# An adapter block feeding an LSTM: the next block's fp32 matmuls as one 128-column tile instead of four 32-column tiles

## The diff under test

One helper issues each fp32 product of the next block as one matmul on all 128 columns, instead of four on 32 columns each with a `tile_position`. All callers (`u`, `mid`, `v`, `x1`, `wx`) change with it; slots, waits and signals stay as they are.

```diff
             def by_columns(dst, weights, rhs, start, stop):
 
-                for g in range(NG):
-                    cols = slice(GROUP * g, GROUP * g + GROUP)
-                    last = nc_mm(dst[cols], weights[:, cols], rhs, start=start, stop=stop, tile_position=(0, GROUP * g))
-                return last
+                return nc_mm(dst, weights, rhs, start=start, stop=stop)
```

## The computation

```
# x (8, 512, 512) fp32: batch, time, features; RANK = 8
# layer 0: LayerNorm -> MLP of cond gives a1, b1, a2, b2 (512 x 8 for each batch)
u   = einsum('btd,bdr->btr', x, a2)
mid = gelu(x @ base_down + einsum('btr,blr->btl', u, b2))
v   = einsum('blr,btl->btr', b1, mid)
x1  = x + x + mid @ base_up.T + einsum('bkr,btr->btk', a1, v)
# layer 1: LSTM over 512 steps, h0 = cond
xW  = x1 @ Wx + b
for t in range(512):
    i, f, o, g = split(xW[:, t] + h @ Wh)      # sigmoid, sigmoid, sigmoid, tanh
    c = f * c + i * g
    h = o * tanh(c)
    out[:, t] = x1[:, t] + h
```

## Where the time went without the edit

| what | before |
|---|---|
| time, median of 3 runs | 2510.31 us (2506.6 to 2512.61) |
| profiled execution, its own time | 2508.11 us |
| its span | 2506.3 us |
| PE (matmul) busy | 2350.2 us (94%), 78753 records |
| PEld (weight load) busy | 2089.3 us (83%) |
| DVE (VectorE) busy | 1868.9 us (75%) |
| ACT (ScalarE) busy | 499.9 us (20%) |
| mean granted TensorE clock | 0.987 of full |

### Profiler output for the unedited kernel

How to read it: one execution, slowest core, us unless ns; L and a number is a source line. 1 busy time by engine, 2 the same in 40 slices (tenths; PEclk the granted TensorE clock), 3 DMA queues, 4 the chain that set the end, 5 groups by cost and what they waited for, 6 DMA issues and landing times.

```text
span 2506.3 us, 168661 instructions
## 1 busy us (share of the span) xinstructions
PE 2350.2 (94%) x78753; PEld 2089.3 (83%) x78753; DVE 1868.9 (75%) x8102; ACT 499.9 (20%) x2178; POOL 36.7 (1%) x20
## 2 busy tenths in 40 slices
PE   4699999999999999999999999999999999999997
PEld 2388888888888888888888888888888888888886
DVE  3167777777778777777777777777777777777776
ACT  2211211212121122121121221212211111222111
POOL 3200000000000000000000000000000000000000
PEclk8799999999999999999999999999999999999999
DMA  9900000000000000000000000000000000000000
GB/s 378 356 9 13 13 5 12 13 13 13 13 11 7 13 13 13 13 13 9 8 13 13 13 13 13 7 11 13 13 13 13 11 7 13 13 13 13 9 8 7
DMA packets 30629, 72.88 MB, mean 29 GB/s; under 512 B 10756, under 2 KB 10976, under 8 KB 28904
## 3 DMA queue, kind: packets, MB, share of 16 engines
q1 hardware_dynamic: 25176, 51.18, 6.1%
q10 hardware_dynamic: 4496, 10.65, 1.1%
q0 software_dynamic: 256, 0.26, 0.0%
HBM read 53.67 MB, written 8.39 MB: 25 GB/s over the span
## 4 chain that ended last, share of the span: by engine, by line
PE 74%; DVE 20%; DMA 2%; issue 2%; POOL 1%; ACT 1%; ACTq 0%; DVEq 0%
PE ps_rec L523 57%; PE ps_prep L442 8%; PE ps_y L442 7%; DVE xw L696 6%; DVE ps_ada L701 4%; DVE w_sb L708 3%; DVE h_sb L723 2%; DVE gates L713 2%; DMA xw<-in_L_cond_Wh_dram 2%; DVE h_sb L718 1%; DVE h_sb L727 1%; PE ps_ada L442 1%; DMA w_sb<-in_L_cond_W_dram 1%; PE ps_ada L504 1%; POOL xw L290 0%
## 5 line engine op out<-in xcount | busy, mean ns | idle before, releaser
L523 PE MATMUL ps_rec<-wh_parts,h_sb 128*32 128x256 bf16 x49152 | 1449.8, 273 | 91.9 <-DVE h_sb L727 85.7
L523 PEld LDWEIGHTS ps_rec<-wh_parts,h_sb 128*32 128x32 bf16 x49152 | 1225.2, 97 | 301.0 <-DVE h_sb L727 218.3
L696 DVE STREAM_TRANSPOSE xw<-ps_rec 128x256 f32<-128x256 f32 x1024 | 469.2, 458 | 304.2 <-PE ps_rec L523 275.6
L442 PE MATMUL ps_prep<-pool_region,wx_sb 128*32 128x128 f32 x16384 | 502.4, 273 | 1.0 <-issue 0.7
L358 ACT ACTIVATE gates<-ps_ada 128x64 f32<-128x64 f32 x1024 | 229.2, 224 | 1369.0 <-DVE ps_ada L701 1350.7
L442 PEld LDWEIGHTS ps_prep<-pool_region,wx_sb 128*32 128x32 f32 x16384 | 453.4, 110 | 5.2 <-issue 3.6
L701 DVE TENSOR_REDUCE ps_ada<-xw 128x64 f32<-128x256 f32 x1024 | 435.2, 425 | 17.6
L361 ACT ACTIVATE ps_turn<-gates 128x16 f32<-128x16 f32 x1024 | 191.8, 187 | 531.3 <-DVE gates L713 531.3
L718 DVE SCALAR_TENSOR_TENSOR h_sb<-gates,ps_turn 128x16 f32<-128x16 f32 x1024 | 188.6, 184 | 129.5 <-ACT ps_turn L361 129.5
L723 DVE TENSOR_TENSOR h_sb<-h_sb 128x16 f32<-128x16 f32 x1024 | 199.6, 195 | 35.5
L727 DVE TENSOR_TENSOR h_sb<-h_sb 128x16 f32<-128x16 f32 x1024 | 192.2, 188 | 17.4
(11 more groups left out here) (90 smaller groups left out, 608.8 us busy)
## 6 DMA issues: line engine op xcount, KB each, us to landing
w_sb<-in_L_cond_W_dram SPq DMA_DIRECT2D x16, 2048.0 KB, 23.2
out_dram<-w_sb SPq DMA_DIRECT2D x256, 32.0 KB, 2.3
x_sb<-in_x_dram SPq DMA_DIRECT2D x248, 32.0 KB, 2.5
xw<-in_L_cond_Wh_dram ACTq DMA_DIRECT2D x4, 1024.0 KB, 13.4
wx_sb<-in_L_cond_Wx_dram ACTq DMA_DIRECT2D x4, 1024.0 KB, 12.4
pool_region<-in_L_cond_W_dram SPq DMA_DIRECT2D x1, 1024.0 KB, 6.4
wx_sb<-in_L_cond_base_up_dram ACTq DMA_DIRECT2D x1, 1024.0 KB, 27.1
down_sb<-in_L_cond_base_down_dram ACTq DMA_DIRECT2D x1, 1024.0 KB, 22.7
```

Of the source, the lines that this page charges most:

```text
L442: last = nc_mm(dst[cols], weights[:, cols], rhs, start=start, stop=stop, tile_position=(0, GROUP * g))
L523: last = nc_mm(ps_rec[nh][GROUP * j:GROUP * j + GROUP, 0:GATES * HU], h_bits[:, c, :, 1], rhs[:, :, u0:u0 + HU], start=(first and w == 0), ...
L696: nc.vector.transpose(xw[par][:, nh, :, :, s:s + LEAD], ps_rec[nh][:, 0:GATES * HU]).then_inc(turn_done[nh], 1)
```

## A guess before measuring

The prediction took a step as a loop between TensorE and VectorE's chain, nearly tied in slots of eight. Its sum was 2510 + 32 - 4 = 2538 us; it predicted 2537 us, range 2509 to 2556.

## Timing with the edit

New time over old: 1.0089, so slower.

The changed kernel takes 2529.54 us (median of 4 runs, 2525.77 to 2534.09) against 2508.45 us before (4 runs): ratio 1.0089, 95% interval 1.0075 to 1.0102. It is slower, by about 21 us. The profiled executions span 2506.3 us before and 2524.0 after, at a granted TensorE clock of 0.987 and 0.991 of full, so the clock isn't where the time went.

The account below looks back on a forecast made before the run.

Parts of the forecast that it names:

- fewer instructions would not stream faster: Slot of eight fp32 matmuls: 16 whole-array records stream in about 1.86 us, against 1.76 us for the 64 tiled ones.
- 0.1 us of dearer streaming: Weight loads in a slot of eight: 16 records on the whole array cost 0.1 us more than 64 in tiles.
- the changes of shape are the larger cost: Between 32-column tiles and the whole array, loads pause 0.20 us going in and 0.17 us going back.
- VectorE's last operation: In a step with eight fp32 matmuls before the change: ends at 1006.87 us; the recurrent loads resume at 1006.92.
- the forecast step of 4.77 us: Step with eight fp32 matmuls: 2.54 + 0.20 + 1.86 + 0.17 = 4.77 us against 4.60, so 0.17 more.
- only the slots of eight pay: 186 steps with eight lose 0.17 us each, 32 us; seven stays under VectorE's chain at 4.55; five and six about even.
- The step with the transposes of the output: Steps with a flip: about even, no cost counted, since a flip already pays the pauses.
- fewer instructions would give 4 us back: TensorE issues a quarter of these instructions; its issue waits of 4.3 and 3.6 us may shrink, 4 us taken off.
- The prediction's way to the other side: Closer whole-array records, return pause hidden: eights stay at 4.60 us, 8 us of issue waits go, 2502 us; faster 0.11.

## Looking back

### Why the prediction was right, and where its sizes were off

**The main cause.** The loop of a step is the recurrent product on TensorE, then VectorE's and ScalarE's chain to the next hidden state; the next block's fp32 products fill TensorE meanwhile. With four tiles their shape is that of the recurrent product, and the loads follow each other without a gap. As one matmul on the whole array they change the shape of the array twice in every step: the loads pause 0.22 us going in and 0.12 us coming back. In a slot of eight products TensorE's order then takes 4.72 us where VectorE's chain takes 4.59, so the 186 steps with eight (six of 16, in 31 blocks) run 0.13 us longer, some 24 us in all. Before, 11 of these steps ran over 0.08 us beyond the median of their slot, after, none, so their intervals together grew by 21.2 us only, and the kernel by 21 us, to 2529.54. Four runs show it: with tiles kept in the slots of eight alone, and the whole array in all others, the kernel took 2505.61 us (ratio to before 1.0001); with one product fewer in each such slot, all of them on the whole array, 2505.83 us; with one product in the middle of each such slot put back on tiles, so that the shape changes four times in place of twice, 2589.42 us. And with only the last product of each such slot on the whole array, and tiles elsewhere, it took 2520.27 us, with a step of 4.68: one changed product brings most of the cost of eight.

**That fewer instructions would not stream faster: right.** An eighth product adds 0.22 us of loads in either shape: 1.76 against 1.54 us for seven in tiles, 1.86 against 1.64 us on the whole array. What the prediction called 0.1 us of dearer streaming is real in size but lies at the end: the last load is 192 ns long in place of 110, once per slot. The Trainium skill's page "TensorEngine Tiling (Array Packing)", under "Key Properties", has that different tiles can execute weight loads and matmuls in parallel. The trace agrees in that tile loads of 110 ns start 0.026 us apart, (1.76 - 0.11) / 63; whole-array loads overlap too, though less (192 ns, 0.11 apart).

**That the changes of shape are the larger cost: right in kind, too large in one term.** The prediction took 0.20 us on entry and 0.17 us on return; measured were 0.22 and 0.12. The 0.17 came from the return after a transpose, whose loads take 140 ns; those of an fp32 product take 192 ns. From the start of the last load of one shape to the start of the first of the other it is 0.31 us in both cases (0.14 + 0.17, 0.19 + 0.12), and 0.31 also on entry (a recurrent load of 97 ns, then 0.21). The pause should have been counted from start to start. The same page of the Trainium skill says under "Key Properties": "Changing tiling mode (not just tile) drains the TensorE". These traces agree in that a gap stands at each change of shape and none between tiles of one shape; that a drain is what fills the gap, the rows don't show. What the prediction calls VectorE's last operation, done at 1006.87 us before the change, is the end of the hidden state's first half; the second half follows 1 us later, while the recurrent loads run, which leaves the sum as it is. With the measured terms, 2.52 + 0.22 + 1.86 + 0.12, the forecast step of 4.77 us becomes 4.72. The loss per step was forecast as 0.17 us; it was 0.13, and 186 times that is 24 us in place of 32. This is the term of the sum that was mis-sized.

**That only the slots of eight pay: nearly right.** Slots of seven stayed at 4.58 to 4.59 us, and the last slot of a block, also of seven, at 4.66, each as before. The step with the transposes of the output was taken as even, because a transpose already pays the two pauses. It grew from 4.63 to 4.71 us, 2.2 us in 31 blocks: at 4.63 it already ran above the 4.58 to 4.59 of VectorE's chain, so it had no slack, and the transposes' loads take 0.47 us behind a whole-array product where they took 0.42, which is the larger part of the 0.08. So this term, put at nothing, was 2.2 us.

**That fewer instructions would give 4 us back: right in size, the reason not shown.** Before, 20 steps ran over 0.08 us longer than the median of their slot; after, none did. Their excess over the median adds up to 4.5 us, 2.7 of it in slots of eight, an estimate from one trace each. These steps went away along with 43,000 of 169,000 instructions, and the waits of the recurrent loads for issue with them. But the kernel with only the last product of each slot of eight on the whole array issues 2,300 fewer instructions than the one before, and its trace has 5 such steps in place of 20; so their number doesn't simply follow the number of instructions, and that the forecast came out here may be luck. With these terms the sum is 24 + 2.2 - 4.5 = 21.7 us; the intervals grew by 21.8.

**The prediction's way to the other side**, that the whole-array records run closer together and the pauses hide behind the wait for VectorE, came true only in half: the pauses do hide in slots of up to seven products, where the loads still wait 0.19 us for VectorE. In the slots of eight the slack was 0.29 us, and the rise 0.42 us: 0.34 of pauses and 0.10 for the longer last load and the stream, less 0.02 in the recurrent loads. That leaves the 0.13 us.

### What to carry to other kernels

When two kinds of matmul alternate on TensorE, keep them in one tile shape, or group them so that the shape changes rarely: here each change took 0.31 us from load to load, nearly three times the 0.11 us between two loads of an fp32 product, and the end of the long steps, which may or may not come of the instructions saved, was worth 4.5 us. A cost that recurs in each iteration is to be set against the slack of that iteration, not against the mean: 105 us of pauses going in were all but free in this kernel while the slots held up to seven products (2505.83 us), and an eighth product in six of 16 slots made them cost 21 us. If the whole array is wanted for a part of the work, put it where the other engine's chain still ends last.

### What the runs showed of the hardware

A change of shape took the same in both directions and for bf16 and fp32 neighbours when it is counted from the start of the last load to the start of the next: 0.31 us to within the 0.01 us of the rows, against 0.026 us between tile loads of one shape (a mean) and 0.11 us between whole-array fp32 loads. The trace books the pause on entry as a wait for "issue", and the one on return, in the steps with eight, stands in no wait at all, since the recurrent loads that follow carry no idle note. Only the gap between the end of one row and the start of the next shows it.
